# Graph and expert network in one kernel: first edge sort counted on TensorE and placed in two parts, the first mixing block pipelined, the first aggregation in groups of one tile

**Profiler page.** How to read it: one execution, slowest core, us unless ns; L and a number is a source line. 1 busy time by engine, 2 the same in 40 slices (tenths; PEclk the granted TensorE clock), 3 DMA queues, 4 the chain that set the end, 5 groups by cost and what they waited for, 6 DMA issues and landing times.

```text
span 3331.4 us, 40723 instructions
## 1 busy us (share of the span) xinstructions
PE 2118.3 (64%) x8676; PEld 1613.4 (48%) x8676; DVE 1631.8 (49%) x4659; ACT 846.4 (25%) x2219; POOL 2020.5 (61%) x2046
## 2 busy tenths in 40 slices
PE   0586766455544554379918867777776663699970
PEld 0354544333333333257715556666665533588860
DVE  6643344355567634310054447777775774300107
ACT  0231221000000002012204445656554401122220
POOL 0577777677777778756656767777776410244430
PEclk9988788666666655589958879999998885699995
DMA  5010000344444551033210034333449700266662
GB/s 147 16 25 2 1 1 2 102 128 129 128 127 127 113 48 29 17 118 111 83 45 18 19 80 104 103 103 102 103 98 77 57 7 32 89 195 199 190 153 109
DMA packets 144994, 277.88 MB, mean 83 GB/s; under 512 B 58182, under 2 KB 75309, under 8 KB 143791
## 3 DMA queue, kind: packets, MB, share of 16 engines
q0 software_dynamic: 81856, 157.04, 22.1%
q1 hardware_dynamic: 61784, 113.88, 10.8%
q10 hardware_dynamic: 1300, 6.40, 0.5%
HBM read 240.59 MB, written 36.58 MB: 83 GB/s over the span
## 4 chain that ended last, share of the span: by engine, by line
PE 30%; POOL 19%; DVE 15%; issue 13%; DVEq 10%; DMA 9%; ACT 2%; POOLq 2%; ACTq 0%; SPq 0%; PEldq 0%
POOL slot L705 16%; PE bank L1151 8%; PE bank L1161 8%; DMA SCR<-tab,gi 7%; PE bank L794 6%; POOL SCR L769 3%; DVEq L1516 2%; DVE WD L1581 2%; POOLq L224 2%; DVE SCR L1510 2%; DVE SCR L1552 1%; PE bank L1362 1%; DVEq L662 1%; PE bank L1367 1%; DMA SCR<-yt 1%
## 5 line engine op out<-in xcount | busy, mean ns | idle before, releaser
L769 POOL DMA_INDIRECT SCR<-tab,gi x960 | 934.1, 973 | 343.0 <-issue 257.3
L705 POOL DMA_INDIRECT slot<-rec,place x782 | 807.6, 1033 | 348.5 <-issue 237.7
L794 PE MATMUL bank<-SCR 128*125 128x256 f32 x896 | 307.6, 507 | 299.9 <-DVE SCR L776 212.2
L794 PEld LDWEIGHTS bank<-SCR 128*125 128x125 f32 x896 | 216.5, 253 | 390.1 <-DVE SCR L776 258.4
L1209 DVE TENSOR_TENSOR xnT<-bank,xnT 128x256 f32<-128x256 f32 x112 | 47.5, 424 | 562.3 <-PE bank L1161 562.3
L1607 PE MATMUL bank<-SCR,WD 128*125 128x256 f32 x1024 | 273.6, 413 | 36.7 <-ACT WD L1595 35.9
L1151 PE MATMUL bank<-xnT,SCR 128*128 128x256 f32 (+1 forms) x896 | 276.8, 464 | 22.5 <-ACT xnT L1183 12.9
L1161 PE MATMUL bank<-SCR 128*128 128x256 f32 x1152 | 261.0, 383 | 18.5 <-ACT SCR L1190 18.5
L1151 PEld LDWEIGHTS bank<-xnT,SCR 128*128 128x128 f32 x896 | 233.4, 322 | 60.2 <-issue 31.8
L1113 POOL DMA_INDIRECT yt<-xnT,toX x112 | 111.1, 992 | 233.3 <-DVE xnT L1209 202.8
L1161 PEld LDWEIGHTS bank<-SCR 128*128 128x128 f32 x1152 | 215.0, 190 | 59.2 <-ACT SCR L1190 23.2
(11 more groups left out here) (277 smaller groups left out, 3580.8 us busy)
## 6 DMA issues: line engine op xcount, KB each, us to landing
SCR<-in_L_ffn_w SPq DMA_DIRECT2D x80, 512.0 KB
SCR<-in_L_ffn_w SPq DMA_DIRECT2D x16, 1024.0 KB
SCR<-tab,gi POOLq DMA_INDIRECT x960, 2.8
slot<-rec,place POOLq DMA_INDIRECT x782
XN<-in_edge_attr SPq DMA_DIRECT2D x48, 256.0 KB, 3.0
hrow<-SCR SPq DMA_DIRECT2D x10, 625.0 KB
SCR<-yt ACTq DMA_DIRECT2D x10, 625.0 KB
xnT<-in_L_ffn_b SPq DMA_DIRECT2D x48, 128.0 KB
```

Of the source, the lines that this page charges most:

```text
L705: p.indirect_dma_start(table, bass.IndirectOffsetOnAxis(ap=place[0:lanes, c:c + 1], axis=0), rec[0:lanes, c, :], None).then_inc(S(f"sent{q ...
L769: p.indirect_dma_start(dst[:, u, :], None, table, bass.IndirectOffsetOnAxis(ap=gi[:, u:u + 1], axis=0)).then_inc(S(f"e_g{w}"), 16)
L794: t.matmul(psum[2 + w % 4][0:R, 0:D], s0[:, u, :], g0[:, u, :], start=(k == 0), stop=(k == GT0 - 1)).then_inc(S("e0_sum"), 1)
```

**Starting point.**

| what | measured |
|---|---|
| median of 3 runs | 3331.02 us (3326.91 to 3331.58) |
| the profiled execution, its span | 3333.19 us, 3331.4 us |
| TensorE busy, share of the span | 2118.3 us, 64% |
| VectorE busy | 1631.8 us, 49% |
| ScalarE busy | 846.4 us, 25% |
| GpSimd busy | 2020.5 us, 61% |
| 400 to 500 us (mix): TensorE, VectorE, ScalarE, GpSimd busy | 69.26, 36.75, 21.32, 76.54 us |
| 800 to 1000 us (gathers): TensorE, VectorE, ScalarE, GpSimd busy | 105.41, 122.70, 15.43, 152.54 us |

**Task.**

```python
xn = layernorm(x)
# L0_gnn: weighted sum over edges, then batch norm and tanh
support = xn @ hamilton(weight)
agg = segment_sum(edge_weight[:, None] * support[dst], src, num_segments=3125)
# L0_mix: linear attention, 8 heads of 32, and a two-layer network
q, k, v = xn @ Wq, xn @ Wk, xn @ Wv
Q, K = elu(q) + 1, elu(k) + 1
KV = einsum('nshd,nshv->nhdv', K, v / L)
Z = 1 / (einsum('nlhd,nhd->nlh', Q, K.sum(1)) + 1e-6)
msg = layernorm((einsum('nlhd,nhdv,nlh->nlhv', Q, KV, Z) * L).reshape(N, L, C) @ Wm) * g1 + b1
msg = layernorm(relu(concat([xn, msg], -1) @ W1) @ W2) * g2 + b2
x = x + tanh(batchnorm(agg)) + xn + msg
x = x + L0_ffn(layernorm(x))            # 8 experts, one per node
# L1_gnn: attention over edges; each edge's score holds a product with its 64 attributes
e = leaky_relu(concat([z[src], z[dst], edge_attr_64]) @ W_att.T)
...                                      # softmax by dst, L1_mix, L1_ffn
```

**Modification.** First sort: the one-hots of all edges (128 x 391 x 25, bf16) are made by VectorE in four instructions, TensorE sums them over lanes in 20 matmuls, and the counts and bases come from that; VectorE then ranks the first 64 columns, releases them to GpSimd (`placed`), and ranks the other 327. The starts of the groups come from one compare and one matmul instead of a pass per block. The second sort uses the same functions, without the split. L0_mix is written out for all 10 runs, and the order on every engine interleaves run n with run n + 1 and the query of run n + 2. The aggregation has groups of one tile, so 416 tiles instead of 448; VectorE compares eight tiles in one instruction, ScalarE multiplies by the weights, GpSimd reads its indices straight from the slots, with a ring of 16 tiles. The edge products move to TensorE (transposes, then a product with the attention weights), with a copy by ScalarE between, and are copied into the records by VectorE when the last tile is added; only then may GpSimd scatter the second sort's columns (`placed` 4).

```diff
-GT0, GT1 = 2, 4
-EU = 16
+GT0, GT1 = 1, 4
+TB0, RING0 = 8, 16
...
 def t_b0(t):
...
+            t_q(t, 0)
+            t_nd(t, 0)
+            t_m(t, 0)
+            t_q(t, 1)
+            for n in range(NR):
+                t_turned(t, n)
+                if n + 1 < NR:
+                    t_nd(t, n + 1)
+                t_hidden(t, n)
+                if n + 1 < NR:
+                    t_m(t, n + 1)
+                if n + 2 < NR:
+                    t_q(t, n + 2)
+                t_y(t, n)
...
 def v_b0(v):
...
+            for n in range(NR):
+                if n >= 1:
+                    v_second(v, n - 1)
+                if n + 1 < NR:
+                    v_msg(v, n + 1)
+                if n >= 1:
+                    v_added(v, n - 1)
+                if n + 1 < NR:
+                    v_first(v, n + 1)
+                if n + 2 < NR:
+                    v_q(v, n + 2)
...
+        CC = 20
+        PART = 5 * CC
+        def v_onehots(v, n):
+            first, end = PARTS[n]
+            w = end - first
+            v.tensor_tensor(oh[:, first:end, :], blkF[:, first:end].unsqueeze(2).broadcast_to([LANES, w, NT]),
+                            iota[:, 0:NT].unsqueeze(1).broadcast_to([LANES, w, NT]), ALU.is_equal
+                            ).then_inc(S("s_oh"), 1)
+        def t_lanes(t, sort):
+            for k, (first, end) in enumerate(CHUNKS):
+                t.wait_ge(S("s_oh"), sort * len(PARTS) + (end - 1) // PART + 1)
+                j = t.matmul(psum[0][:, 0:(end - first) * NT], upto[:, :],
+                             oh[:, first:end, :].rearrange("p c b -> p (c b)"),
+                             start=(k == 0), stop=(k == len(CHUNKS) - 1))
+            j.then_inc(S("s_lanes"), 1)
+            t.wait_ge(S("s_incl"), sort + 1)
+            t.matmul(psum[0][:, 0:NT], last[:, :], incl[:, :], start=True, stop=True).then_inc(S("s_sums"), 1)
+        def v_ranks(v, blocks_, first, end, carry=False):
+            at = slice(first, end)
+            for n, b in enumerate(blocks_):
+                v.tensor_tensor_scan(run[:, n, at], one_row[:, at], oh[:, at, b], offs[:, b:b + 1],
+                                     ALU.mult, ALU.subtract)
+            v.drain()
+            for n, b in enumerate(blocks_):
+                v.copy_predicated(pos[:, at], ohm[:, at, b], run[:, n, at])
+                if carry:
+                    v.tensor_copy(offs[:, b:b + 1], run[:, n, end - 1:end])
+                v.drain()
...
+        def p_edges0(p):
+            for t in range(T0):
+                u = t % RING0
+                if t >= RING0:
+                    p.wait_ge(S("e0_sum"), t - RING0 + 1)
+                    p.sem_inc(S("holds_waits"), 1)
+                p.indirect_dma_start(g0[:, u, :], None, tab0,
+                                     bass.IndirectOffsetOnAxis(ap=slots_[:, t, 1:2].bitcast(I32), axis=0)
+                                     ).then_inc(S(f"e0_in{u // 4}"), 16)
+        def v_cmp(v, b):
+            if b >= 2:
+                v.wait_ge(S("e0_sel"), TB0 * (b - 1))
+            v.tensor_tensor(cmp[:, b % 2, :].rearrange("p (k r) -> p k r", k=TB0),
+                            iota[:, 1:R + 1].unsqueeze(1).broadcast_to([128, TB0, R]),
+                            slots_[:, b * TB0:(b + 1) * TB0, 0].unsqueeze(2).broadcast_to([128, TB0, R]), ALU.is_equal
+                            ).then_inc(S("e0_cmp"), 1)
+        def a_sel(a, b):
+            a.wait_ge(S("e0_cmp"), b + 1)
+            for k in range(TB0):
+                t = b * TB0 + k
+                if t >= RING0:
+                    a.wait_ge(S("e0_sum"), t - RING0 + 1)
+                a.activation(sel[:, t % RING0, :], cmp[:, b % 2, k * R:(k + 1) * R], ACT.Identity,
+                             scale=slots_[:, t, 2:3]).then_inc(S("e0_sel"), 1)
+        def t_e0(t, b):
+            for k in range(TB0):
+                n = b * TB0 + k
+                if n >= 4:
+                    t.wait_ge(S("e0_acc"), n - 3)
+                t.wait_ge(S("e0_sel"), n + 1)
+                if n % 4 == 0:
+                    t.wait_ge(S(f"e0_in{n % RING0 // 4}"), 64 * (n // RING0 + 1))
+                t.matmul(psum[2 + n % 4][0:R, 0:D], sel[:, n % RING0, :], g0[:, n % RING0, :], start=True, stop=True
+                         ).then_inc(S("e0_sum"), 1)
...
+        def v_te(v):
+            v.wait_ge(S("te_done"), NTE)
+            v.tensor_copy(rec[:, 0:FULL, 2], psum[1][:, 0:FULL])
...
 gpsimd
             p.wait_ge(S("placed"), 1)
             p.wait_ge(S("slots_clear"), 16 * CLEARS)
-            p_columns(p, 0, 0, EC, slot0)
+            p_columns(p, 0, 0, SOON, slot0)
+            p.wait_ge(S("placed"), 2)
+            p_columns(p, 0, SOON, EC, slot0)
             barrier(p, "pool")
-            with p.Fori(0, T0 // EU) as i:
-                p_gather(p, 0, i, GT0, EU, tab0, g0)
-            p.wait_ge(S("placed"), 2)
+            p_edges0(p)
+            p.wait_ge(S("placed"), 4)
             p_columns(p, 1, 0, GATED, slot1)
...
 vector
+            v_cmp(v, 0)
+            for b in range(1, NB0 + 1):
+                if b < NB0:
+                    v_cmp(v, b)
+                v_acc0(v, b - 1)
+                if b == 1:
+                    v_sort_start(v)
+                    v_keys(v, dstI, srcI)
+                elif 2 <= b < 2 + len(PARTS):
+                    v_onehots(v, b - 2)
+                elif b == BASED:
+                    v_bases(v, 1, GT1)
+                elif BASED < b <= BASED + -(-NT // 2):
+                    first = (b - BASED - 1) * 2
+                    v_ranks(v, range(first, min(first + 2, NT)), 0, EC)
+                elif b == GROUPED:
+                    v_edges_placed(v, T1)
+                    v_group_starts(v, G1, gblk1, 1)
+            v_te(v)
+            v.drain().then_inc(S("placed"), 1)
```

More of the change, by code:

```diff
@@ L116, in gps_kernel @@
         no_edge = sb("no_edge", [LANES, 1])
+        upto = sb("upto", [128, 128], BF16)
+        last = sb("last", [128, 128])
+        att2 = sb("att2", [128, 2])
+        incl = sb("incl", [128, NT])
         gi = sb("gi", [128, EU1], I32)
@@ L418, in t_q, with width, q_ps, num_ps @@
-        def t_q(t, tile, nt):
+        RUNS = []
+        for first in range(0, NT, U5):
+            RUNS += [(first + TOKS[0][0], TOKS[0][1]), (first + TOKS[1][0], TOKS[1][1])]
+        NR = len(RUNS)
+        def width(n):
+            return RUNS[n][1] * R
+        def q_ps(f, n):
+            return psum[4 + f][:, 0:width(n)]
+        def num_ps(h, n):
+            return psum[2 + 2 * h][:, 0:width(n)]
+        def den_ps(h, n):
+            return psum[3 + 2 * h][:, 0:width(n)]
+        def m_ps(k):
+            return psum[2 + k // 2][0:R, (k % 2) * 256:(k % 2) * 256 + 256]
@@ L476, in a_q, with t_nd @@
-        def a_q(a, n, nt):
+        def t_nd(t, n):
+            w = width(n)
+            t.wait_ge(S("b0_Q"), n + 1)
+            if n >= 1:
+                t.wait_ge(S("b0_mn"), n)
+            for h in range(2):
+                t.matmul(den_ps(h, n), ksx[:, h, :], QT[:, h, 0:w], start=True, stop=True
+                         ).then_inc(S("b0_den"), 1)
+            for h in range(2):
+                t.matmul(num_ps(h, n), kvbd[:, h, :], QT[:, h, 0:w], start=True, stop=True
+                         ).then_inc(S("b0_num"), 1)
@@ new lines, in t_m, with t_turned @@
+        def t_m(t, n):
+            t.wait_ge(S("b0_msg"), 2 * n + 2)
+            for j in range(RUNS[n][1]):
+                for h in range(2):
+                    k = t.matmul(m_ps(j), msgT[:, h, j * R:(j + 1) * R], wm[:, h, :], start=(h == 0), stop=(h == 1))
+            k.then_inc(S("b0_m"), 1)
+        def t_turned(t, n):
+            t.wait_ge(S("b0_mn"), n + 1)
+            if n >= 1:
+                t.wait_ge(S("b0_h"), 4 * n)
+            for h in range(2):
+                for j in range(RUNS[n][1]):
+                    k = t.transpose(mt_ps(h)[:, j * R:(j + 1) * R], mn[:, j, h * 128:(h + 1) * 128], ident[0:R, 0:R])
+            k.then_inc(S("b0_mt"), 1)
@@ new lines, in t_hidden @@
+        def t_hidden(t, n):
+            tile, w = RUNS[n][0], width(n)
+            t.wait_ge(S("b0_mT"), n + 1)
+            for f in range(4):
+                if f >= 2:
+                    t.wait_ge(S("b0_h"), 4 * n + f - 1)
+                for h in range(4):
+                    src_t = xnT[:, h, tile * R:tile * R + w] if h < 2 else mT[:, h - 2, 0:w]
+                    k = t.matmul(h_ps(f, n), w1[:, h, f * 128:(f + 1) * 128], src_t, start=(h == 0), stop=(h == 3))
+                k.then_inc(S("b0_hp"), 1)
@@ new lines, in t_y @@
+        def t_y(t, n):
+            t.wait_ge(S("b0_h"), 4 * n + 4)
+            if n >= 1:
+                t.wait_ge(S("b0_yr"), n)
+            for j in range(RUNS[n][1]):
+                for f in range(4):
+                    k = t.matmul(y_ps(j), hT[:, f, j * R:(j + 1) * R], w2[:, f, :], start=(f == 0), stop=(f == 3))
+            k.then_inc(S("b0_y"), 1)
+        def t_b0(t):
```

(193 more changed lines are left out.)

277 lines of the change are left out of this document (96 added, 181 removed).

**Forecast.** GpSimd's indirect DMAs were taken to bound the kernel from first column to experts; -57 (sort) - 41 (gathers) + 20 (stalls, lateness) + 9 (wait) = -69 us, and about 1 us for index copies, gave 3261 us, 8 in 10 between 3228 and 3300.

**Outcome.** The kernel now needs 1.2% less time.

The changed kernel takes 3289.4 us (median of 4 runs, 3287.05 to 3292.5) against 3329.03 us for the kernel before in the same comparison: a ratio of 0.9881, 95% interval 0.9864 to 0.9898, about 40 us or 1.2% faster. Its profiled execution spans 3287.2 us, 44.2 us less than that of before.

The account below looks back on a forecast made before the run.

Parts of the forecast that it names:

- First sort: Start to first column: one-hots about 12 us, sums and bases 5, ranks of 64 columns 17; first column at about 53 us, gain 57.
- that wait: Before the first column: the cleared table is written too by about 53 us.
- the first term: Ranking the other 327 columns, about 40 us of VectorE, hides behind GpSimd's first 64 columns of 1.28 us, 82 us.
- Mix: Pipelined mix takes about 280 us instead of 375, ends near 510 us before the columns, earning only room for the sort's gain.
- The step that failed: In the mix: TensorE was busy 69 of 100 us, so pipelined about 280 us instead of 375.
- Gathers: Aggregation: 416 gathers at 1.276 us take 531 us, 41 us less, before 15 us and 5 us charged for delays.
- The 15 us: In the gathers: charge for stalls of GpSimd behind VectorE's 1,000-element compares, 15 us.
- Wait for the edge products: Second sort's columns wait for edge products, copied only after the last accumulation: about 9 us more.
- Everything behind: From the second sort's first column to the end: should keep its length.
- The slower outcome: Gather ring waits on VectorE's 13 us turns, 676 us in all; mix stays at 375 us: 3426 us; slower has chance 0.04.

**Why the forecast had the direction right and the gain too large.**

The forecast was 3261 us in a range of 3228 to 3300 us; 3289.4 us was measured, 40 us gained instead of 69 or, by the two profiled spans, 44. In share of the time that is 1.2% instead of 2.1%: clear of the noise, but under a limit of 2% for calling a kernel faster it counts as the same, to which the forecast gave a chance of 0.03.

**The main cause of the gain is the first sort.** GpSimd's indirect DMAs are the path from the first column of edges to the experts, and nothing else in this stretch lets them go faster. Counting on TensorE and ranking only 64 columns first lets them start at 53.5 us instead of 109.8 us. The first gather comes 48.0 us earlier. The changed sort and mix alone, with the old aggregation, take 3285.2 us, no slower than the whole change. With the old mix put back into the changed kernel the first gather still comes 24.6 us earlier than before; the other 23.4 us need the sort and the mix together.

**First sort: right, the last 4 us in part by luck.** From 15 us on, one-hots of 12 us, sums and bases of 5 us and 64-column ranks of 17 us were forecast, which is 49 us, and 53 us for the first column, when the cleared table is written too. Measured were 10.5, 4.0 and 18.8 us, and VectorE released the columns at 50.0 us. What released GpSimd, at 53.5 us, was the zero fill of the slot table. The forecast named that wait, but sized it from no row.

**The columns behind it: the first term mis-sized.** The forecast took 327 ranked columns to be free, since they run beside GpSimd's first 64 columns. The ranking is hidden in time, but is not free: while VectorE ranks, a column takes 1.31 or 1.44 us instead of 0.97 us, 9.4 us over 24 columns. With the masked copies made twice, the ranks end at 112 us instead of 92 us, the slow columns last exactly as much longer, and the first gather comes 5.6 us later.

**Mix: the role right, the time far off.** About 280 us were forecast for the pipelined mix, ending near 510 us; it took some 227 us and ended at 450 us. The step that failed took TensorE's busy time of before as fixed. The mix is 830 matmuls in either kernel, but TensorE was busy 261.1 us with them before and 206.5 us after. In the same 150 us of the mix TensorE's granted clock was 0.82 before, between the levels of 1.2 and 2.4 GHz, and TensorE waited up to 4.5 us at a time for VectorE; after, it was 1.00, the 2.4 GHz level, and TensorE waited 2.9 us in all. A matmul of the hidden layer that reads the normalised message took 636 ns on average with 375 columns and 519 ns with 250 before, 478 and 374 ns after. With the old mix put back into the changed kernel the clock in the mix is 0.82 again and TensorE is busy 258.5 us, so it is the order of the mix that decides both: closing gaps made the work itself shorter. The Trainium skill, TensorE: Matmul & The Clock Gate, HAM oscillation — how this bites in real kernels, describes such re-throttling by waits between groups of matmuls; these two windows agree. As the mix is off the path, none of this shows in the time; but with the old mix put back the kernel takes 3314.9 us, because that one ends at 601 us, behind the columns at 571 us. The pipelining is what lets the sort's gain through, as was forecast.

**Gathers: the main cause of the gain that is missing.** 416 gathers at 1.276 us, plus 15 us for GpSimd's stalls behind the new compares and 5 us for VectorE or TensorE late in the turns, were forecast as 551 us; 563.4 us were measured. Nothing was late: GpSimd never waited more than 0.3 us for the ring. The pace without stalls was 1.25 us, or 520 us in all, and the stalls are 43.5 us, where the forecast held about 31 us (15, 5, and the 11 us that the pace of before already contained). Two terms were mis-sized. The 15 us, which stood on no row, measured 23.4 us: they are the eight-tile compare, a VectorE instruction of 1.19 us with two operands in SBUF, 52 times. And the stalls beside the rest of VectorE's work, 11 us in the pace of before, grew to about 20 us, since the new second sort lengthens gathers beside its one-hots (7.1 us), masked copies (7.4 us) and scans (5.0 us); the forecast left them as they were. With eight compares of one tensor operand each the stalls fall to 21 us and the kernel takes 3267.8 us, some 22 us less, although VectorE works longer. It is the two operands and not the length of the compare: 27 scatters that lie wholly inside one-operand reciprocals of 3.27 to 4.83 us took 0.97 us each, like any other.

**Wait for the edge products: right in kind, 9 us forecast, 12 us measured.** The copies themselves take 0.8 us; the wait is for the last gathers to land and be added, which the old order did beside the next columns. With the copies ahead of the last eight adds the 12 us are gone and the kernel takes 3279.0 us.

**Everything behind kept its length**, 2133.5 us in both. The slower outcome that the forecast named, a ring that waits for VectorE and a mix that stays at 375 us, did not come, by the two measurements above.

Together: 48.0 us from the sort and the columns, 8.0 us from the gathers, -11.9 us from the wait, which is 44.1 of the 44.2 us between the two profiled spans (40 us between the medians). The forecast's 25 us too many, 69 against 44, are 10 us up to the first gather, 12 us in the gathers and 3 us in the wait. The 40 us that 32 gathers fewer should bring were spent on stalls (32 us more than before) and on the wait (12 us).

**What to carry to other kernels.**

When GpSimd's indirect DMAs are the path, look at what VectorE runs beside them by its operands and not by its busy time: here one instruction with two SBUF tensors was quicker on VectorE than eight with one, and cost the kernel 22 us. Where an engine runs straight on from one stage into the next, a new dependency at the seam costs the whole latency of the last item, 12 us here, and moving the release ahead of the last batch gives it back. A part that earns nothing alone can be what another part's gain needs: judge both together, by putting each back in turn. Here only the mix was put back alone, which cost half of the 48 us at the first gather; the sort was not.

**What the runs showed of the hardware that was not expected.**

- A GpSimd indirect DMA of 0.95 us, with a 0.30 us distance to the next, took up to 3.44 us beside VectorE's one-hots of 2,500 elements a partition (2.75 us with two operands in SBUF) and the compare right behind them. Beside the compares of 1.19 us the lengthening was about 0.7 us for each gather that was long (23.4 us over 33).
- Beside f32 compares with one tensor operand (0.28 us median) it was 0.07 us each (1.5 us over 20 gathers), and beside one-operand reciprocals of up to 4.83 us nothing: 27 scatters of 0.965 to 0.973 us.
- GpSimd falls into step with VectorE's loop: columns of 1.31 and 1.44 us in turn beside a loop of 3.36 us, and 1.30, 1.29 and 1.45 us beside one of 4.96 us.
- Closing TensorE's gaps in the mix raised its granted clock from 0.82 to 1.00, and 619 matmuls ran in the 150 us of 333.
